# Two of four weight groups joined as three products of high and low parts

## The chip, the cores and the metric

The kernel runs on one core of a Trainium2 chip. Its time is the device time of one execution in microseconds (us), and kernels are compared by the median over several runs. The engines are TensorE (PE in the rows; its weight loads are PEld), VectorE (DVE), ScalarE (ACT), GpSimd (POOL) and SyncE (SP), which here only issues transfers. Each works through its own list of instructions in order and waits on semaphores.

## What is computed

One decoder layer in fp32 on 16 sequences of 100 tokens with 512 columns: windowed self-attention with 16 heads, cross-attention to a context of 128 columns, and a mixture of 32 experts with 4 chosen per token. The change lies in the output projection of the self-attention:

```python
x = attn.transpose(0, 2, 1, 3).reshape(b, t, G, H // G * D)      # G = 4 groups of 4 heads of 128
x = jnp.einsum('btgi,gio->btgo', x, out_w1).reshape(b, t, G * INTER)
return x @ out_w2
```

Both factors are weights, so the product of the two can be taken once: for each head, 128 rows of `out_w1[g]` times the 512 rows of `out_w2` that belong to group g give a joined weight of 128 x 512.

## The kernel before

The whole layer is one program, each engine's list written out by hand. Before the loop over the sequences, `join` makes the 16 joined weights, called heads below. Head n belongs to group n // 4. A head is four fp32 matmuls (line 405), with 128 columns of `w1` as the weights that stand in the array and 512 columns of `w2` moving through it, added up in one of the four PSUM banks `wb[n % 4]`.

The raw weights of a group are 128 x 4096 numbers, loaded in two halves of 1 MB. There are two places for them: groups 0 and 2 use `w_x`, groups 1 and 3 the upper half of `resid`. SyncE loads groups 0 and 1 at once; a load of group 2 or 3 waits until TensorE is done with the four heads that used its place (`s.wc_ps`). Between group 1 and group 2 in SyncE's list stand the query, key and value weights (1.8 MB) and the rows of sequences 1 to 7 (1.4 MB). After head 11, SyncE loads the weights of the cross-attention and the router (`ld_wx`, line 299) over group 2's place, and TensorE waits for these before its first loop step (`pe.wait_ge(s.ld_wx, 64)`).

A product of two fp32 matrices can also be made from three cheaper ones. Each factor is split into a high part, rounded to the format `fp32r`, and a low part, the rest; then high x high, high x low and low x high are added (`split_product`, lines 391 to 393). The loop multiplies the joined weights in this way already, as do the experts. So each finished head is split: ScalarE copies it from PSUM as its high part (`joined`, line 815, shown in the trace at the helper's line 809), and VectorE subtracts that from PSUM for the low part (line 1128). A bank of PSUM is free for head n once the low part of head n - 4 is made (`s.low`).

TensorE's order is: heads 0 to 7, transposes of the first normed rows (line 411), head 8, the compression of the first rows (lines 423 and 427), head 9, the queries of the first rows (line 434), heads 10 to 13, the first loop step with heads 14 and 15 in it. ScalarE and VectorE follow in the same order, with the work on the first rows in between; the key scale (line 1182) is the last of that work before the first step.

Of the kernel before, what the change touches and what calls it, by code (L numbers as in the profile page):

```python
# [7 lines left out]
NB, T, HID = 16, 100, 512  # L8
NH, D = 16, 128
# [5 lines left out]
P = 128  # L15
# [17 lines left out]
fp32, bf16 = mybir.dt.float32, mybir.dt.bfloat16  # L33
f32r = mybir.dt.float32r
i32, u32 = mybir.dt.int32, mybir.dt.uint32
ALU, ACT, AX = mybir.AluOpType, mybir.ActivationFunctionType, mybir.AxisListType

class Signals:

    def __init__(self, new):  # L40
        self.ld_x0, self.ld_x, self.ld_const, self.ld_w, self.ld_wx, self.ld_half0 = new("ld_x0 ld_x ld_const ld_w ld_wx ld_half0")
        self.ld_half1, self.ld_ctx, self.ld_gate, self.ld_up, self.ld_down = new("ld_half1 ld_ctx ld_gate ld_up ld_down")
        self.wqk, self.passed = new("wqk passed")
        self.wc_ps, self.high, self.low, self.oT_high = new("wc_ps high low oT_high")
        self.h3_st, = new("h3_st")
        self.ln1_stats, self.ln1_var, self.ln1_rstd, self.ln1_h, self.ln2_stats = new("ln1_stats ln1_var ln1_rstd ln1_h ln2_stats")
        self.ln2_var, self.ln2_rstd, self.ln2_h = new("ln2_var ln2_rstd ln2_h")
        self.ln3_stats, self.ln3_var, self.ln3_rstd, self.ln3_xc, self.ln3_g = new("ln3_stats ln3_var ln3_rstd ln3_xc ln3_g")
        self.ln3_h, self.ln3_base = new("ln3_h ln3_base")
        self.h1T_ps, self.h1T, self.hq_ps, self.hqT, self.kv_ps, self.kv = new("h1T_ps h1T hq_ps hqT kv_ps kv")  # L50
        self.v, self.q_ps, self.q_out, self.q_parts, self.q_rot, self.q_ssq = new("v q_ps q_out q_parts q_rot q_ssq")
        self.qk_var, self.qk_rstd = new("qk_var qk_rstd")
        self.k_parts, self.k_rot, self.k_scaled, self.kT_ps, self.kT, self.qT_ps = new("k_parts k_rot k_scaled kT_ps kT qT_ps")
        self.qT = new("qT")[0]
        self.s_ps, self.s_scaled, self.s_max, self.s_shift, self.s_sink = new("s_ps s_scaled s_max s_shift s_sink")
        self.p_exp, self.e_sink, self.p_sum, self.p_den, self.p_norm = new("p_exp e_sink p_sum p_den p_norm")
        self.pT_ps, self.pT, self.o_ps, self.oT, self.x1_ps, self.x1 = new("pT_ps pT o_ps oT x1_ps x1")
        self.h2T_ps, self.h2T, self.ck_ps, self.ck, self.cv_ps, self.cv = new("h2T_ps h2T ck_ps ck cv_ps cv")
        self.qp_ps, self.qp, self.sx_ps, self.sx, self.sx_max, self.sx_shift = new("qp_ps qp sx_ps sx sx_max sx_shift")
        self.px_exp, self.px_sum, self.px_norm, self.pxT_ps, self.pxT = new("px_exp px_sum px_norm pxT_ps pxT")  # L60
        self.oxT_ps, self.oxT, self.x2_ps, self.x2 = new("oxT_ps oxT x2_ps x2")
        self.h3T_ps, self.h3s, self.lg_ps, self.lg = new("h3T_ps h3s lg_ps lg")
        self.topi, self.topd, self.top_exp, self.top_w, self.onehot = new("topi topd top_exp top_w onehot")
        self.chosen, self.ohw, self.wd, self.hx_st = new("chosen ohw wd hx_st")
        self.rank_ps, self.rank, self.rank_used, self.slots, self.scat = new("rank_ps rank rank_used slots scat")
        self.sh_g, self.sh_u, self.sh_silu, self.sh_act, self.sh_y_ps, self.sh_y = new("sh_g sh_u sh_silu sh_act sh_y_ps sh_y")
        self.sh_st0, self.sh_st1, self.pad_st, self.sh_high, self.sh_low = new("sh_st0 sh_st1 pad_st sh_high sh_low")
        self.ix_ld, self.ix_T, self.idx, self.cnt = new("ix_ld ix_T idx cnt")


# [22 lines left out]
def build(nc, a, out):  # L93

    with ExitStack() as ctx:
# [4 lines left out]
        def place(name, shape, dt, at):  # L100

            return nc.alloc_sbuf_tensor_at(name, shape, dt, offset=base + 4 * at)
# [10 lines left out]
        s, m, o = Signals(semaphores("")), ExpertSignals(semaphores("m_")), LateSignals(semaphores("o_"))  # L113
# [5 lines left out]
        w_x_at = used[0]  # L119
# [5 lines left out]
        work_at = used[0]  # L125
# [33 lines left out]
        shtmp, prod = ckT, qpT  # L159
        cv, normw = (sb(n, [T, HID]) for n in ("cv", "normw"))  # L160

        at = WX + 4 * HXW
# [17 lines left out]
        region = used[0]  # L180
# [36 lines left out]
        shh, shl = ([place(f"sh{p}{i}", [P, QW], f32r, tiles[2 * i + j]) for i in range(6)] for j, p in enumerate("hl"))  # L217
# [19 lines left out]
        h3d = nc.dram_tensor("h3_columns", [P, NB, KC * T], fp32, kind="Internal").ap()  # L237

        half = [[t[:, 0:2048], t[:, 2048:4096]] for t in (w_x, resid[:, HID * NB // 2:HID * NB])]
        block = ctx.enter_context(nc.Block())  # L240

        split_order = ("sg", "h0", "su", "h1", "sd", "h2", "h3")
# [144 lines left out]
        def _(pe):  # L387
# [8 lines left out]
            def join(heads):  # L396

                for n in heads:
                    g, i = n // 4, n % 4
                    pe.wait_ge((s.ld_half0, s.ld_half1)[g % 2], 32 * (g // 2 + 1))  # L400
                    if n >= 4:
                        pe.wait_ge(s.low, n - 3)
                    for k in range(4):
                        w1, w2 = half[g % 2]
                        last = mm(wb[n % 4], w1[:, 512 * k + P * i:512 * k + P * (i + 1)],
                                  w2[:, 512 * k:512 * (k + 1)], start=k == 0, stop=k == 3)
                    last.then_inc(s.wc_ps, 1)

            def to_columns(dst, src, n=KC, w=P):
# [254 lines left out]
            def shared_outer(g):  # L664
                if g == 0:
                    pe.wait_ge(s.low, split_of("sd"))
                    pe.wait_ge(s.x2, NB)
                    pe.wait_ge(s.rank_used, NB)
                pe.wait_ge(s.sh_low, 4 * g + 4)
                for t in range(4):  # L670
                    if g > 0:
                        pe.wait_ge(s.sh_y, 4 * (g - 1) + t + 1)
                    for f in range(4):
                        n, c, w = (4 * g + f) % 6, slice(T * t, T * (t + 1)), slice(512 * f, 512 * (f + 1))
                        last = split_product(wb[t][0:T, :], shh[n][:, c], shl[n][:, c], w_sdh[:, w], w_sdl[:, w], f == 0, f == 3)
                    last.then_inc(s.sh_y_ps, 1)
# [128 lines left out]
        def _(act):  # L805
            fn = nc.scalar.activation

            def copy(dst, src):
                return fn(dst, src, ACT.Copy)  # L809

            def joined(heads):

                for n in heads:
                    act.wait_ge(s.wc_ps, n + 1)
                    copy(wch[:, 512 * n:512 * (n + 1)], wb[n % 4]).then_inc(s.high, 1)

            def ln1_columns(c, bank):
                act.wait_ge(s.h1T_ps, c + 1)
                act.wait_ge(s.kv_ps, c)
                copy(h1T[:, :], bank[:, 0:QW]).then_inc(s.h1T, 1)  # L820
# [122 lines left out]
                    act.wait_ge(s.x2_ps, b - 1)  # L943
                    copy(oxT[:, :], wb[1][:, 0:QW]).then_inc(s.oxT, 1)

            joined(range(0, 8))
            ln1_columns(0, qb[0])
            joined(range(8, 9))
            compressed(0, qb)
# [20 lines left out]
            def shared_inner(n):  # L970

                act.wait_ge(s.sh_g, n + 1)
                if n > 0:
                    act.wait_ge(s.sh_act, n)
                fn(shtmp[:, :], qb[n % 2][:, 0:QW], ACT.Silu).then_inc(s.sh_silu, 1)
                act.wait_ge(s.sh_act, n + 1)
                if n == 4:
                    act.wait_ge(s.ln3_base, NB)
                if n >= 6:
                    act.wait_ge(s.sh_y_ps, 4 * ((n - 6) // 4 + 1))  # L980
                copy(shh[n % 6][:, :], prod[:, :]).then_inc(s.sh_high, 1)

            def columns_out(c):

# [125 lines left out]
        def _(dve):  # L1110
# [13 lines left out]
            def joined(heads):  # L1124
                for n in heads:
                    w = slice(512 * n, 512 * (n + 1))
                    dve.wait_ge(s.high, n + 1)
                    tt(wcl[:, w], wb[n % 4], wch[:, w].bitcast(fp32), ALU.subtract).then_inc(s.low, 1)

            def row(c):  # L1130
                return resid[0:T, bass.ds(HID * c, HID)]
# [219 lines left out]
            wait_alone(dve, s.ld_x0, 16)  # L1351
            ln_stats(0, 0, s.ln1_stats, s.ln1_var)
            ln1_apply(0)
            joined(range(0, 9))
            rotate_keys(0)
            joined(range(9, 10))
            rotate(0)
# [14 lines left out]
            def shared_product(n):  # L1372

                dve.wait_ge(s.sh_silu, n + 1)
                dve.wait_ge(s.sh_u, n + 1)
                if n > 0:
                    dve.wait_ge(s.sh_low, n)
                tt(prod[:, :], shtmp[:, :], qb[2 + n % 2][:, 0:QW], ALU.mult).then_inc(s.sh_act, 1)  # L1378

            def shared_low(n):  # L1380
                dve.wait_ge(s.sh_high, n + 1)
                if n == 4:
                    dve.wait_ge(s.ln3_base, NB)
                if n >= 6:
                    dve.wait_ge(s.sh_y_ps, 4 * ((n - 6) // 4 + 1))
                tt(shl[n % 6][:, :], prod[:, :], shh[n % 6][:, :].bitcast(fp32), ALU.subtract).then_inc(s.sh_low, 1)  # L1386

            def shared_inner(n):
                shared_product(n)
# [283 lines left out]
```

## Time and profile before

| | |
|---|---|
| median of 3 runs | 1190.68 us |
| lowest and highest | 1186.55 and 1194.47 us |
| the profiled execution | 1187.81 us |
| its span, first to last instruction | 1185.9 us |
| TensorE busy | 96% of the span |
| VectorE, ScalarE, GpSimd busy | 68%, 50%, 29% |
| mean granted TensorE clock | 0.989 of full speed |

Times in the rows are us from the start of the span unless they say ns. A row of the timeline gives the start, the length and what ran, then in brackets how long the engine had been idle and what ended that. An fp32 matmul leaves two records, a product of `fp32r` parts one. A granted clock of 1.00 is 2.4 GHz, 0.50 is 1.2 GHz. Matmuls overlap, so the time of one is read from the distance between starts.

### The profile page before, as it was taken

The numbers are of one execution on the slowest core, as the hardware profiler recorded it, in microseconds if no ns is written. First come the engines' busy times: TensorE is split into PE (matmuls) and PEld (weight loads), VectorE is DVE, ScalarE is ACT, GpSimd is POOL, SyncE is SP. The second block draws the span as 40 slices with busy tenths as digits, with TensorE's granted clock in tenths as the row PEclk, the third lists the DMA queues.
The fourth block names the chain that finished last, engine by engine and source line by source line (L and its number), as shares of the span: only waits on it lengthen the run. The fifth ranks groups of instructions, "written<-read, shape, count | busy, mean of one in ns | idle before, by whom it ended". The sixth has DMA issues, their size and how long they took to land. (4 is left out here: it accounts for less than half of the span.)

```text
span 1185.9 us, 21051 instructions
## 1 busy us (share of the span) xinstructions
PE 1141.3 (96%) x7761; PEld 901.9 (76%) x7762; DVE 811.3 (68%) x1392; ACT 594.3 (50%) x1404; POOL 344.8 (29%) x279
## 2 busy tenths in 40 slices
PE   6989999999999999999999989999999999999995
PEld 3457677777767777776777666887889999999994
DVE  1255797889789878978987886643266666666662
ACT  1334554565455446545544644421146666666662
POOL 0011103211311221131123112222046666666643
PEclk9999999999999999999999989999999999999998
DMA  8450000000000000000000005042089999999974
GB/s 279 143 175 19 1 9 10 14 16 2 16 14 9 9 14 16 8 10 14 9 9 16 14 10 204 9 163 80 28 293 264 258 261 280 269 274 271 271 148 54
DMA packets 62598, 117.59 MB, mean 99 GB/s; under 512 B 10932, under 2 KB 14564, under 8 KB 62388
## 3 DMA queue, kind: packets, MB, share of 16 engines
q1 hardware_dynamic: 44820, 82.46, 20.6%
q0 software_dynamic: 17728, 34.44, 14.6%
q8 instruction: 33, 0.54, 0.2%
q14 instruction: 17, 0.14, 0.0%
HBM read 93.55 MB, written 28.13 MB: 103 GB/s over the span
## 5 line engine op out<-in xcount | busy, mean ns | idle before, releaser
L1503 POOL TENSOR_TENSOR rall<-qkv_var,phalf 100x17 f32<-100x17 f32 x16 | 49.1, 3071 | 404.4 <-DVE qkv_var L1177 404.4
L391 PE MATMUL QS<-xh,wh 128*128 128x256 f32 x512 | 147.2, 288 | 0.0
L392 PE MATMUL QS<-xl,wh 128*128 128x256 f32 x512 | 144.8, 283 | 0.0
L393 PE MATMUL QS<-xh,wl 128*128 128x256 f32 x512 | 144.8, 283 | 0.0
L1581 POOL DMA_INDIRECT out_rows<-work,idx x64 | 106.1, 1658 | 101.3 <-DMA out_rows<-work,idx 47.1
L391 PE MATMUL W<-wch,oth 128*100 128x512 f32 x256 | 105.1, 410 | 0.0
L392 PE MATMUL W<-wcl,oth 128*100 128x512 f32 x256 | 100.6, 393 | 0.0
L393 PE MATMUL W<-wch,otl 128*100 128x512 f32 x256 | 100.4, 392 | 0.0
L392 PEld LDWEIGHTS QS<-xl,wh 128*128 128x128 f32 x512 | 98.2, 192 | 1.2
L391 PEld LDWEIGHTS QS<-xh,wh 128*128 128x128 f32 x512 | 98.0, 191 | 1.2
L393 PEld LDWEIGHTS QS<-xh,wl 128*128 128x128 f32 x512 | 98.1, 192 | 0.0
L1448 DVE TENSOR_TENSOR wl<-raw,wh 128x2048 fp32r<-128x2048 f32 (+1 forms) x48 | 84.5, 1759 | 12.1 <-ACT wh L809 11.6
L1503 POOL TENSOR_TENSOR rstd<-var,phalf 100x1 f32<-100x1 f32 (+1 forms) x48 | 30.2, 630 | 178.2 <-DVE var L1138 121.0
L809 ACT ACTIVATE work<-W 128x400 f32<-128x400 f32 (+1 forms) x132 | 55.8, 507 | 31.8 <-PE W L593 31.7
L1472 DVE TENSOR_TENSOR work<-work,QS 128x256 f32<-128x256 f32 x64 | 26.8, 419 | 64.3 <-ACT work L1077 40.8
L809 ACT ACTIVATE wh<-raw 128x2048 fp32r<-128x2048 f32 (+1 forms) x48 | 70.8, 1474 | 0.0
L462 PEld LDWEIGHTS W<-h2T,w_x 128*128 128x128 f32 x512 | 59.6, 192 | 8.1 <-ACT h2T L809 5.0
L1533 POOL DMA_INDIRECT expert_lists<-tok,slot x56 | 57.2, 1022 | 16.3 <-issue 16.3
L462 PE MATMUL W<-h2T,w_x 128*128 128x100 f32 x512 | 59.4, 274 | 0.0
L809 ACT ACTIVATE work<-QS 100x400 f32<-100x400 f32 (+1 forms) x76 | 41.7, 616 | 33.7 <-DVE work L1169 23.3
L529 PE MATMUL W<-w_x,oxT 128*100 128x512 f32 x128 | 58.4, 599 | 0.0
L434 PE MATMUL QS<-w_up,hqT 128*100 128x512 f32 x128 | 57.5, 592 | 0.0
(225 smaller groups left out, 2863.3 us busy)
## 6 DMA issues: line engine op xcount, KB each, us to landing
raw<-in_w SPq DMA_DIRECT2D x24, 1024.0 KB
raw<-in_w SPq DMA_DIRECT2D x24, 512.0 KB
work<-in_w SPq DMA_DIRECT2D x8, 1024.0 KB
work<-in_w SPq DMA_DIRECT2D x8, 512.0 KB
hx_rows<-h3x SPq DMA_DIRECT2D x16, 212.5 KB
h_columns<-h3s SPq DMA_DIRECT2D x16, 200.0 KB, 1.9
h3T<-h_columns SPq DMA_DIRECT2D x4, 800.0 KB, 15.2
out_rows<-ytiles POOLq DMA_DIRECT2D x14, 200.0 KB, 2.5
```

The costliest lines, as they stand in the source:

```text
L391: mm(dst, ah, bh, start=start, stop=False)
L392: mm(dst, ah, bl, start=False, stop=False)
L393: return mm(dst, al, bh, start=False, stop=stop)
L434: mm(qb[i][0:T, :], hqT[:, :], w_up[:, 512 * i:512 * (i + 1)], start=True, stop=True).then_inc(s.q_ps, 1)
L462: last = mm(wb[1][:, T * i:T * (i + 1)], w_q[:, 512 * k + P * i:512 * k + P * (i + 1)], h2T[:, T * k:T * (k + 1)], start=k == 0, stop=k == ...
L529: last = mm(wb[3][0:T, :], oxT[:, T * k:T * (k + 1)], w_out[:, 512 * k:512 * (k + 1)], start=k == 0, stop=k == KC - 1)
L809: return fn(dst, src, ACT.Copy)
L1448: tt(wl[e % 2][:, c], slots_w[e % RING][:, c], wh[e % 2][:, c].bitcast(fp32), ALU.subtract).then_inc(m.wl, 1)
L1472: tt(ea[:, 256 * v:256 * (v + 1)], et[:, 256 * v:256 * (v + 1)], QS[:, 1280 + 512 * v:1536 + 512 * v], ALU.mult).then_inc(m.act, 1)
L1503: return nc.gpsimd.tensor_tensor(out=dst, in0=src, in1=phalf[:, 0:src.shape[1]], op=ALU.pow)
L1533: nc.gpsimd.indirect_dma_start(table, on_rows(slot[:, k:k + 1]), tok[:, :], None)\
L1581: nc.gpsimd.indirect_dma_start(out, on_rows(idx[:, NE * j + e:NE * j + e + 1]), Y[e % 2][:, 512 * j:512 * (j + 1)], None, compute_op=ALU.a ...
```

## The change

Groups 1 and 2 (heads 4 to 11) are joined as three products of parts. For each, ScalarE copies the two halves of the raw weights into new high parts (`join_weights`), VectorE subtracts them and writes the low parts over the raw weights, and TensorE waits for both low parts (`s.part_low`) before its first product of the group. Groups 0 and 3 are joined as before. The high parts of group 1 lie in `work`, those of group 2 in the places of heads 12 to 15 in `wch` and `wcl`, which are free until then. SyncE's order and waits are unchanged. Two semaphores of a later stage, `sh_high` and `sh_low`, are used for this too and renamed; their counts there start at 4 (these lines of the diff are left out).

```diff
+        join_high = {1: [place(f"join1h{i}", [P, 2048], f32r, work_at + 2048 * i) for i in range(2)],
+                     2: [place(f"join2h{i}", [P, 2048], f32r, wch_at + NH * HID * i + 512 * 12) for i in range(2)]}
+        join_low = {g: [place(f"join{g}l{i}", [P, 2048], f32r, at + 2048 * i) for i in range(2)]
+                    for g, at in ((1, region + HID * NB // 2), (2, w_x_at))}
...
+                    if g in join_high:
+                        pe.wait_ge(s.part_low, 2 * g)
                     for k in range(4):
                         w1, w2 = half[g % 2]
-                        last = mm(wb[n % 4], w1[:, 512 * k + P * i:512 * k + P * (i + 1)],
-                                  w2[:, 512 * k:512 * (k + 1)], start=k == 0, stop=k == 3)
+                        a, c = slice(512 * k + P * i, 512 * k + P * (i + 1)), slice(512 * k, 512 * (k + 1))
+                        if g in join_high:
+                            (h1w, h2w), (l1w, l2w) = join_high[g], join_low[g]
+                            last = split_product(wb[n % 4], h1w[:, a], l1w[:, a], h2w[:, c], l2w[:, c], k == 0, k == 3)
+                        else:
+                            last = mm(wb[n % 4], w1[:, a], w2[:, c], start=k == 0, stop=k == 3)
...
+            def join_weights(g):
+
+                act.wait_ge((s.ld_half0, s.ld_half1)[g % 2], 32 * (g // 2 + 1))
+                for i in range(2):
+                    copy(join_high[g][i][:, :], half[g % 2][i]).then_inc(s.part_high, 1)
...
-            joined(range(0, 8))
+            joined(range(0, 2))
+            join_weights(1)
+            joined(range(2, 6))
+            join_weights(2)
+            joined(range(6, 8))
             ln1_columns(0, qb[0])
...
+            def join_weights(g):
+                for i in range(2):
+                    dve.wait_ge(s.part_high, 2 * (g - 1) + i + 1)
+                    tt(join_low[g][i][:, :], half[g % 2][i], join_high[g][i][:, :].bitcast(fp32), ALU.subtract)\
+                        .then_inc(s.part_low, 1)
...
-            joined(range(0, 9))
+            joined(range(0, 2))
+            join_weights(1)
+            joined(range(2, 6))
+            join_weights(2)
+            joined(range(6, 9))
             rotate_keys(0)
```

This is ScalarE's list during the joins, before the change: `wch<-W` is the copy of a finished head, `h1T` the first transposed columns, `hqT` and `kvs` the results of the compression. A count at the end stands for that many rows.

```order
L809 ACTIVATE wch<-W 128x512 [waits wc_ps] x8
L809 ACTIVATE h1T<-QS 128x400 [waits kv_ps,h1T_ps]
L809 ACTIVATE wch<-W 128x512 [waits wc_ps]
L809 ACTIVATE hqT<-QS 128x100 [waits q_ps,hq_ps]
L809 ACTIVATE kvs<-QS 100x256 [waits k_rot,v,kv_ps]
```

And this is the same place with the change, where `join1h` and `join2h` are the high parts of groups 1 and 2 (the helper stands at line 820 there):

```order
L820 ACTIVATE wch<-W 128x512 [waits wc_ps] x2
L820 ACTIVATE join1h_173<-resid 128x2048 [waits ld_half1]
L820 ACTIVATE join1h_174<-resid 128x2048
L820 ACTIVATE wch<-W 128x512 [waits wc_ps] x4
L820 ACTIVATE join2h_175<-w_x 128x2048 [waits ld_half0]
L820 ACTIVATE join2h_176<-w_x 128x2048
L820 ACTIVATE wch<-W 128x512 [waits wc_ps] x2
L820 ACTIVATE h1T<-QS 128x400 [waits kv_ps,h1T_ps]
```

The eight copies that stood in one piece are now parted by two pairs of large copies, each pair behind a wait for a group's load; the copies of heads 6 and 7 and of the first columns stand behind the second wait.

TensorE's list from head 4 on, before the change, where each `L405` row with a wait is the first matmul of a head:

```order
L405 MATMUL W<-resid 128x512 [waits low,ld_half1]
L405 MATMUL W<-resid 128x512 x3
L405 MATMUL W<-resid 128x512 [waits low,ld_half1]
L405 MATMUL W<-resid 128x512 x3
L405 MATMUL W<-resid 128x512 [waits low,ld_half1]
```

And with the change, the start of head 4:

```order
L396 MATMUL W<-join1h_174,join1h_173 128x512 [waits part_low,low,ld_half1]
L397 MATMUL W<-join1l_178,join1h_173 128x512
L398 MATMUL W<-join1h_174,join1l_177 128x512
L396 MATMUL W<-join1h_174,join1h_173 128x512
L397 MATMUL W<-join1l_178,join1h_173 128x512
```

Where a head had four fp32 matmuls it now has twelve products of parts, and its first one waits for the low parts besides the load and the bank.

## Rows read from the trace of the kernel before

**Rows 1.** Page, part 1: busy us, share of span, instructions, by engine.
```profile
PE 1141.3 (96%) x7761; PEld 901.9 (76%) x7762; DVE 811.3 (68%) x1392; ACT 594.3 (50%) x1404; POOL 344.8 (29%) x279
```

**Rows 2.** Busy by stretch of the start: PE, PEld, DVE, ACT, POOL; PE clock; DMA share; GB/s.
```profile
30.00:40.00 10.00, 10.00 (x28) 4.63 (x27) 2.08 (x3) 2.19 (x4) 0.00 (x0) 1.00 0.73 208
...
60.00:70.00 10.00, 7.05 (x31) 3.74 (x30) 3.11 (x8) 2.50 (x7) 3.07 (x1) 1.00 1.03 374
```

**Rows 3.** Groups by form, 0 to 130 us: the join's matmuls of group 1 (and 3).
```profile
L405 PE MATMUL W<-resid 128*128 128x512 f32 x64 | 28.0, 593 | 0.0
```

**Rows 4.** Timeline of the joins: start, us, engine, line, operation, count [idle <- releaser].
```profile
8.97 15.67 PE L405 MATMUL W<-w_x 128*128 128x512 f32 x32 [8.97 <-DMA w_x<-in_out_w]
...
17.81 0.60 ACT L809 ACTIVATE wch<-W 128x512 fp32r<-128x512 f32 x1 [2.83 <-PE W L405]
...
21.24 0.60 ACT L809 ACTIVATE wch<-W 128x512 fp32r<-128x512 f32 x1 [2.84 <-PE W L405]
...
24.48 13.90 PE L405 MATMUL W<-resid 128*128 128x512 f32 x32
...
38.55 3.68 PE L405 MATMUL W<-w_x 128*128 128x512 f32 x8
...
58.40 7.03 PE L405 MATMUL W<-resid 128*128 128x512 f32 x16
```

**Rows 5.** Timeline of one expert, PE: products of high and low parts.
```profile
901.41 0.40 PE L391 MATMUL W<-wh,eh 128*128 128x512 f32 x1
...
904.16 0.28 PE L391 MATMUL QS<-xh,wh 128*128 128x256 f32 x1
904.27 0.28 PE L392 MATMUL QS<-xl,wh 128*128 128x256 f32 x1
```

**Rows 6.** Groups by form, 880 to 1180 us: splits of 2048 columns.
```profile
L1448 DVE TENSOR_TENSOR wl<-raw,wh 128x2048 fp32r<-128x2048 f32 x23 | 52.7, 2293 | 5.4 <-ACT wh L809 5.4
...
L809 ACT ACTIVATE wh<-raw 128x2048 fp32r<-128x2048 f32 x23 | 43.8, 1906 | 0.0
```

**Rows 7.** Timeline of one expert, ACT and then DVE: the same splits.
```profile
901.12 1.91 ACT L809 ACTIVATE wh<-work 128x2048 fp32r<-128x2048 f32 x1
902.92 0.37 ACT L1073 ACTIVATE work<-QS 128x256 f32<-128x256 f32 x1
...
903.06 2.29 DVE L1448 TENSOR_TENSOR wl<-work,wh 128x2048 fp32r<-128x2048 f32 x1 [0.23 <-ACT wh L809]
```

**Rows 8.** Timeline of SyncE's queue: second loads of groups 1 and 2 issued.
```profile
10.36 0.51 SPq L285 DMA_DIRECT2D resid<-in_out_w  x1
...
25.08 0.51 SPq L285 DMA_DIRECT2D w_x<-in_out_w  x1
```

**Rows 9.** Issues: KB, us from issue to landing; groups 1, 2, 3, then router weights.
```profile
resid<-in_out_w SPq DMA_DIRECT2D x1, 1024.0 KB, 8.2
...
w_x<-in_out_w SPq DMA_DIRECT2D x1, 1024.0 KB, 13.4
...
resid<-in_out_w SPq DMA_DIRECT2D x1, 1024.0 KB, 7.6
...
w_r<-in_routerT SPq DMA_DIRECT2D x1, 64.0 KB, 8.3
```

**Rows 10.** DMA around the landing of group 2 (columns as in Rows 2).
```profile
38.00:39.00 1.00, 1.00 (x6) 0.61 (x5) 0.00 (x0) 0.59 (x2) 0.00 (x0) 1.00 0.00 0
```

**Rows 11.** Timeline: last weight issue, the key scale, and PE's first step.
```profile
60.03 0.89 SPq L299 DMA_DIRECT2D w_r<-in_routerT  x1
...
63.71 0.35 DVE L1182 SCALAR_TENSOR_TENSOR kr<-kr,rall,wqk 100x128 f32<-100x128 f32 x1 [0.35 <-POOL rall L1503]
...
68.38 0.28 PE L541 MATMUL QS<-ident,kr 100*128 100x100 f32 x1 [2.95 <-issue]
```

**Rows 12.** PE after a wait in the last loop step, and its clock then.
```profile
701.15 2.91 PE L593 MATMUL W<-ident,work 100*100 100x100 f32 x16 [4.66 <-DVE work L1314]
...
698.50:705.30 6.80, 4.15 (x19) 3.50 (x20) 6.04 (x6) 2.01 (x4) 0.00 (x0) 0.50 0.00 0
```

More of the change, by code:

```diff
@@ L66, in __init__ @@
         self.sh_g, self.sh_u, self.sh_silu, self.sh_act, self.sh_y_ps, self.sh_y = new("sh_g sh_u sh_silu sh_act sh_y_ps sh_y")
-        self.sh_st0, self.sh_st1, self.pad_st, self.sh_high, self.sh_low = new("sh_st0 sh_st1 pad_st sh_high sh_low")
+        self.sh_st0, self.sh_st1, self.pad_st, self.part_high, self.part_low = new("sh_st0 sh_st1 pad_st part_high part_low")
         self.ix_ld, self.ix_T, self.idx, self.cnt = new("ix_ld ix_T idx cnt")
@@ L239, in build @@
         half = [[t[:, 0:2048], t[:, 2048:4096]] for t in (w_x, resid[:, HID * NB // 2:HID * NB])]
+        wch_at = region + NB * HID
+        join_high = {1: [place(f"join1h{i}", [P, 2048], f32r, work_at + 2048 * i) for i in range(2)],
+                     2: [place(f"join2h{i}", [P, 2048], f32r, wch_at + NH * HID * i + 512 * 12) for i in range(2)]}
+        join_low = {g: [place(f"join{g}l{i}", [P, 2048], f32r, at + 2048 * i) for i in range(2)]
+                    for g, at in ((1, region + HID * NB // 2), (2, w_x_at))}
         block = ctx.enter_context(nc.Block())
@@ L668, in shared_outer @@
                     pe.wait_ge(s.rank_used, NB)
-                pe.wait_ge(s.sh_low, 4 * g + 4)
+                pe.wait_ge(s.part_low, 4 + 4 * g + 4)
                 for t in range(4):
@@ L980, in shared_inner @@
                     act.wait_ge(s.sh_y_ps, 4 * ((n - 6) // 4 + 1))
-                copy(shh[n % 6][:, :], prod[:, :]).then_inc(s.sh_high, 1)
+                copy(shh[n % 6][:, :], prod[:, :]).then_inc(s.part_high, 1)
             def columns_out(c):
@@ L1376, in shared_product @@
                 if n > 0:
-                    dve.wait_ge(s.sh_low, n)
+                    dve.wait_ge(s.part_low, 4 + n)
                 tt(prod[:, :], shtmp[:, :], qb[2 + n % 2][:, 0:QW], ALU.mult).then_inc(s.sh_act, 1)
             def shared_low(n):
-                dve.wait_ge(s.sh_high, n + 1)
+                dve.wait_ge(s.part_high, 4 + n + 1)
                 if n == 4:
@@ L1385, in shared_low @@
                     dve.wait_ge(s.sh_y_ps, 4 * ((n - 6) // 4 + 1))
-                tt(shl[n % 6][:, :], prod[:, :], shh[n % 6][:, :].bitcast(fp32), ALU.subtract).then_inc(s.sh_low, 1)
+                tt(shl[n % 6][:, :], prod[:, :], shh[n % 6][:, :].bitcast(fp32), ALU.subtract).then_inc(s.part_low, 1)
             def shared_inner(n):
```

## The prediction

> **What bounds the kernel now.** I read the busy shares first, then the stretch in which the change lies, then its timeline in order. TensorE is busy 96% of the span [rows 1], and in the joins it is busy all the time (10.00 of 10 us, ScalarE 2.19, VectorE 2.08) [rows 2]. So a join's time is TensorE's time until it has to wait for something, and the other two engines have room. The timeline shows how regular it is: ScalarE takes a finished head every 3.43 us (17.81, then 21.24), so a head (4 fp32 matmuls, each with two records: 64 records for the 8 heads of groups 1 and 3) costs 3.43 us [rows 3, 4]. Heads 4 to 7 and the first transposes fill TensorE from 24.48 to 38.55, heads 8 to 11 with the first compression and queries from 38.55 to 58.40 [rows 4].
>
> What follows head 11 matters too. Its end lets SyncE load the cross-attention weights over group 2's place. The last of these, the router weights, is issued at 60.03 and lands 8.3 us later, at 68.33; TensorE, 2.95 us idle by then, starts its first step at 68.38 [rows 9, 11]. So the first step comes 9.98 us after head 11 ends: whatever moves the end of head 11 moves the rest of the kernel by as much. I find no later slack that takes it up, TensorE being 96% busy.
>
> **What the change removes and adds on TensorE.** Eight heads (4 to 11) of 4 fp32 matmuls become 12 products of high and low parts each. The trace has this very shape: in an expert, 12 products with 128 weight columns and 512 moving columns run from 901.41 to 904.16, 2.75 us, or 0.229 us each [rows 5]. A head therefore goes from 3.43 to 2.75 us, 0.68 us less, and four heads save 2.72 us. If nothing waited, eight would save 5.4 us. The Trainium skill ("TensorE: Matmul & The Clock Gate", section Back-to-back issue gap) gives about 131 ns for a matmul of 512 columns in a sustained stream; by it a head would be 1.57 us and group 2 would save 7.4 us (an estimate from that page). The trace contradicts it for this shape with 0.229 us, and I use the trace.
>
> **What it adds on ScalarE and VectorE.** Each of the two groups needs two copies of 128x2048 on ScalarE (1.91 us each; the next operation starts 1.80 after one starts) and two subtractions on VectorE (2.29 us each), and a subtraction starts at the end of its copy (903.03, 903.06) [rows 6, 7]. Neither can start before the group has landed. From the landing the chain is: 1.93 to the first subtraction, about 2.21 until the second can start (an estimate, 2.29 less the 0.1 by which neighbours overlap, as the copies do), 2.29 for the second, so 6.4 us before the first product of the group may start. Before the change TensorE could start at the landing itself.
>
> **Group 1.** Its second load is issued at 10.36 and lands 8.2 later, at 18.56; ScalarE has finished head 1 at 18.41 [rows 4, 8, 9]. The parts are ready at 18.6 + 6.4 = 25.0 to 25.1. TensorE wants to start head 4 at 24.48, so it loses 0.6, then gains 4 x 0.68, and ends head 7 near 36.1; with the transposes (14.07 - 4 x 3.43 = 0.35) it is free near 36.5, some 2.1 us earlier than before. Head 2's own copy waits on ScalarE behind the two big ones, from 21.24 to about 22.3, and its low part on VectorE until 25.1. Head 6 needs them only at about 30.6, so this costs nothing.
>
> **Group 2.** Here is the step that decides. Its load starts when head 3 ends, which the change doesn't move: the second half is issued at 25.08 and lands 13.4 us later, at 38.48 [rows 8, 9]. It is late because the residual rows and the weights of the queries and keys stand ahead of it in SyncE's queue; the same half takes 8.2 us in group 1 and 7.6 in group 3. The DMA engines confirm it: nothing moves any more between 38 and 39 us [rows 10]. Before, this was just hidden, since TensorE came to head 8 at 38.55. After, TensorE is free at 36.5 and the load is still not there, so the whole 2.1 us that group 1 gained are lost. Then the split begins: 38.5 + 6.4 to 6.5 = 45.0. Head 8 starts at 45.0 and not at 38.55: **6.45 us late**, after 8.5 us in which TensorE has nothing.
>
> Behind the waiting copy on ScalarE stand the copies of heads 6 and 7 and the first transposed columns; they need 0.6, 0.6 and 0.5 us (an estimate from the 0.60 of the same copy) after 42.2, so they are done by 44, ahead of TensorE. On VectorE the low parts of heads 6 and 7 come after 45.0; heads 10 and 11 ask for them, over 8 us later. All this costs nothing.
>
> **The clock.** The trace shows what an idle TensorE pays. In the last loop step it waits 4.66 us, starts at 701.15, and the granted clock of 698.5 to 705.3 is 0.50 (1.2 GHz), 4.15 us of it with work [rows 12]. At the start, after 8.97 idle, 32 records need 24.48 - 8.97 = 15.51 us, and the next 32 take 4 x 3.43 = 13.72, so the restart costs 1.79 us [rows 4]. After 8.5 us idle I expect the same at head 8. Bounds: 0 if the clock stays up; 3.4 if the restart has twice the slow work of the row at 701.15 (half of 4.15 is 2.1, so this is beyond it). I take 1.8, from the start, whose idle time is nearest.
>
> **The sum.** Head 8 late: +6.45. Four shorter heads: -2.72. Restart at half clock: +1.8. Together **+5.5 us** at the end of head 11 (63.9), with everything after it moved by as much. Two things could hold up the first step further. The key scale, now done at 64.06 against 68.38 [rows 11], moves with the queries, which lie behind heads 8 and 9 and before the gains of heads 10 and 11, so by about 6.9; it keeps some 2.9 of its 4.3 us. Heads 12 and 13 keep their 7.03 us [rows 4] and fit into the 9.98 us after head 11 as before. So the profiled execution, 1187.81 us, would be 1193.3. That execution was 2.87 below the median of the three runs (1190.68), and these spread over 8 us; the prediction is for the median: 1190.7 + 5.5 = **1196.2 us**.
>
> **The rivals.**
> 1. *The clock stays up.* For it: after the 2.95 us of idle time at 68.38 nothing in the rows shows a slow restart. Against: [rows 4, 12], with idle times nearer to 8.5. Then +6.45 - 2.72 = +3.7: 1194.4.
> 2. *The clock costs more*, a restart twice as slow as the start's (3.4) and a second fall at a wait that moved. Then +6.45 - 2.72 + 3.4 + 1.8 = +8.9: 1199.6.
> 3. *Group 2 lands early, and the kernel gets faster.* If its second half took group 3's 7.6 us, it would land at 32.7, the parts would be ready at 39.2, the idle time would be only 2.7 us, and the sum 0.65 - 2.72 = -2.1: 1188.6. It decides from a landing before 38.48 - 3.73 = 34.75. Against it: what stands ahead of this load in the queue is the same as before, and its 13.4 us are measured with it.
> 4. *The products run closer.* 256-column products start 0.11 us apart (904.16, 904.27) [rows 5]; at 0.12 for the 512-column ones the four heads of group 2 would save 8.0, the sum being +6.45 - 8.0 + 1.8 = +0.3: 1191.0. This is the direction of the skill's figure above. The row of this shape is against it.
> 5. *A wait that I do not see* (a split slowed by both engines on the same memory, the key scale taking over the first step): +12 or more, 1203 and up.
>
> **How the numbers follow.** Forecast 0.66; clock stays up 0.12; clock costs more 0.09; early landing 0.05; closer products 0.02; unseen wait 0.06. The forecast's own range, with restarts of 0 to 3.4, is 1194.4 to 1197.8 before the scatter of the runs (4 us to either side). The range takes in rivals 1 to 3: **1189 to 1203**. About 1% (12 us) is what a measurement of this kernel can tell from no change. Faster by more than that would need more than all eight heads' gain: 0.02. Slower needs rival 5 or rival 2 with more: 0.06. Within 1%: 0.92.
>
> **What the changed profile would show.** TensorE's 512-column products of heads 4 to 11 at 0.229 us; two splits per group of 1.9 and 2.3 us; head 4 near 25.1; TensorE idle from about 36.5 to 45.0, with the splits of group 2 starting at the landing near 38.5; a clock of 0.50 behind it; the first step near 73.9 instead of 68.4. I am wrong if group 2 lands well before 38, if no idle stretch of some 8 us shows, or if the first step moves and the end does not move with it.

## The result, and the profile after

| | runs | median us | lowest to highest | ratio to before, same chip (95%) |
|---|---|---|---|---|
| before | 4 | 1189.85 | 1186.55 to 1194.47 | |
| changed | 4 | 1203.75 | 1200.54 to 1212.57 | 1.010 [1.0065, 1.0134] |
| before, later | 32 | 1193.10 | 1187.87 to 1207.52 | |
| changed, later | 12 | 1197.93 | 1194.43 to 1214.16 | 1.0050 [1.0029, 1.0070] |

The change makes the kernel slower. The forecast was 1196.2 us, 5.5 more than before. The first four runs gave 13.9 more, 0.75 us above the upper end of the range; twelve later ones gave 4.8 more by the medians and 6.0 by the ratio (3.5 to 8.3 by its interval). The medians are of all runs and the ratios leave out those over 1.5% above the fastest of their kernel, so a ratio need not be the quotient of the medians. The profile of the first measurement is one of its slower executions (1206.86 us, span 1205.0 against 1185.9), so it shows both the step that the prediction describes and something else, far behind it.

First the place of the change. TensorE's timeline of the changed kernel (start, us, engine, line, operation, count, idle time before and what ended it); `join1h`, `join1l`, `join2h`, `join2l` are the high and low parts of groups 1 and 2:

```profile
8.83 16.76 PE L417 MATMUL W<-w_x 128*128 128x512 f32 x32 [8.83 <-DMA w_x<-in_out_w]
...
25.83 0.47 PE L396 MATMUL W<-join1h,join1h 128*128 128x512 f32 x1 [0.24 <-DVE join1l L1154]
...
37.07 0.51 PE L422 MATMUL QS<-ident,work 100*128 100x100 f32 x4
45.07 0.77 PE L396 MATMUL W<-join2h,join2h 128*128 128x512 f32 x1 [7.49 <-DVE join2l L1154]
45.63 0.63 PE L397 MATMUL W<-join2l,join2h 128*128 128x512 f32 x1
46.06 0.63 PE L398 MATMUL W<-join2h,join2l 128*128 128x512 f32 x1
...
63.88 7.03 PE L417 MATMUL W<-resid 128*128 128x512 f32 x16
73.94 0.28 PE L552 MATMUL QS<-ident,kr 100*128 100x100 f32 x1 [3.03 <-DMA w_r<-in_routerT]
```

TensorE is done with group 1 and the transposes by 37.6 and then has nothing for 7.49 us; head 8 starts at 45.07 (38.55 in [rows 4]), head 12 at 63.88 (58.40), the first step at 73.94 (68.38 in [rows 11]). Why it waits stands in the rows of SyncE's queue (the issue, and below it KB and us to landing), ScalarE and VectorE of the same kernel:

```profile
26.03 0.51 SPq L290 DMA_DIRECT2D w_x<-in_out_w  x1
...
w_x<-in_out_w SPq DMA_DIRECT2D x1, 1024.0 KB, 12.4
...
38.49 3.71 ACT L820 ACTIVATE join2h<-w_x 128x2048 fp32r<-128x2048 f32 x2 [6.22 <-DMA w_x<-in_out_w]
...
40.43 4.49 DVE L1154 TENSOR_TENSOR join2l<-w_x,join2h 128x2048 fp32r<-128x2048 f32 x2 [7.44 <-ACT join2h L820]
```

The load's second half lands at 38.4, ScalarE splits from 38.49, VectorE from 40.43 to 44.92: the idle time runs to the landing and then through the split. The same by stretch (columns as in [rows 2]), with the granted clock in the column before the DMA share:

```profile
37.60:41.70 4.10, 0.00 (x0) 0.00 (x0) 1.27 (x1) 3.21 (x2) 0.00 (x0) 1.00 0.75 246
41.70:45.00 3.30, 0.00 (x0) 0.00 (x0) 3.30 (x3) 1.86 (x4) 0.00 (x0) 0.50 0.88 336
45.00:48.60 3.60, 3.53 (x9) 2.81 (x10) 1.12 (x2) 0.00 (x0) 0.00 (x0) 0.51 0.02 5
48.60:52.00 3.40, 3.40 (x22) 2.87 (x20) 0.69 (x1) 0.85 (x2) 0.00 (x0) 1.00 0.00 0
```

The clock falls to 0.50 (1.2 GHz) during the wait, and the first 3.6 us of group 2 run at it: 9 products there, 22 in the next 3.4 us.

The first step's delay then stays. Matching rows of VectorE's residual additions, before and after, are 5.5 us apart in every loop step up to 680 us. This is one of them, before and then after:

```profile
308.10 0.69 DVE L1334 TENSOR_TENSOR resid<-resid,W 100x512 f32 x1 [2.53 <-PE W L393]
```

```profile
313.65 0.69 DVE L1361 TENSOR_TENSOR resid<-resid,W 100x512 f32 x1 [2.54 <-PE W L398]
```

What the later part of this one execution adds is another matter. Behind the loop, at the last product of the router, the clock fell in both kernels, for 6.8 us before (from 736.0) and 10.2 us after (from 741.5), and the experts come 6.7 later instead of 5.5. And from expert 16 on GpSimd, which adds the experts' rows to the output by indirect DMA, falls behind:

```profile
1036.47 1.64 POOL L1612 DMA_INDIRECT out_rows<-work,idx  x1 [5.58 <-DMA out_rows<-work,idx]
1038.41 2.37 POOL L1612 DMA_INDIRECT out_rows<-work,idx  x1 [0.31 <-issue]
1041.09 2.97 POOL L1603 DMA_INDIRECT work<-hx_rows,idx  x1 [0.30 <-issue]
...
1049.24 1.63 POOL L1612 DMA_INDIRECT out_rows<-work,idx  x1 [3.83 <-DMA out_rows<-work,idx]
...
1195.23 1.56 POOL L1612 DMA_INDIRECT out_rows<-work,idx  x1 [0.30 <-issue]
```

A scatter waits 5.58 us for an earlier one to land, the next issues take 2.4 and 3.0 us, and GpSimd doesn't catch up. (Scatters wait for earlier ones in the profile of before too, 16 times and up to 4.58 us, and GpSimd doesn't fall behind there.) In the changed kernel its gathers come late too, so that TensorE waits for them (0.85 us at 1112.83, 1.42 at 1123.83); the last expert is 10.8 us late. The last scatter starts at 1195.23, against 1176.02 in the profile of before: 19.2 us, of which 5.55 come from the joins, 1.15 arise between the loop and the first expert, where the clock was low for longer, 4.1 in the waits for gathers and 8.4 in the scatters behind the last expert.

### The profile page after: what moved, and what is told of

It reads as the page before. It is cut to its first block and busy times, and to the rows that moved or that the text cites. A ratio compares the mean times of both kernels' runs of the same rounds, so it can differ in the third digit from the quotient of the medians.

```text
span 1205.0 us, 21123 instructions
## 1 busy us (share of the span) xinstructions
PE 1142.4 (95%) x7793; PEld 911.8 (76%) x7794; DVE 819.7 (68%) x1396; ACT 602.6 (50%) x1408; POOL 356.5 (30%) x279
## 5 line engine op out<-in xcount | busy, mean ns | idle before, releaser
L1612 POOL DMA_INDIRECT out_rows<-work,idx x64 | 117.7, 1839 | 103.1 <-ACT work L1079 46.8
L1564 POOL DMA_INDIRECT expert_lists<-tok,slot x56 | 57.4, 1024 | 16.3 <-issue 16.3
```

The lines of the kernel that those rows point to most:

```text
L1564: nc.gpsimd.indirect_dma_start(table, on_rows(slot[:, k:k + 1]), tok[:, :], None)\
L1612: nc.gpsimd.indirect_dma_start(out, on_rows(idx[:, NE * j + e:NE * j + e + 1]), Y[e % 2][:, 512 * j:512 * (j + 1)], None, compute_op=ALU.a ...
```

## The experiments

My theory: the loss is the idle time at head 8, because group 2's load lands at 38.5 whatever TensorE does and 6.4 us of splitting stand behind it, and it is passed on whole; the remainder of the first measurement is not the change. The rivals: the splits themselves or the three products cost something elsewhere; the clock is the main price; the falling behind of the scatters is a consequence of the change. Beside each run stands its ratio to the runs of the kernel before on the same chip, with its 95% interval. Line numbers move by a few from kernel to kernel.

**The changed kernel again, many times.** No edit.

> The changed kernel once more, to see how its times spread. The first four executions lay 13.9 us above the kernel before by the medians, of which the profile shows 5.55 at the first step, about 1 near 740 us and the rest behind expert 15. Theory S (the start is all that the change does, the rest is chance in the scatters of the expert stage): the first step is 5.5 later again, and over more executions the medians differ by 5 to 8 us. Theory L (a later start of the loop is paid a second time in the expert stage): the medians differ by 12 to 15 us again, and the scatters fall behind in this profile too.

1197.93 us (12 runs), 1.0050 [1.0029, 1.0070]. Its profile (1196.06 us, 1.9 below the median) has the step and not the falling behind:

```profile
45.43 0.77 PE L396 MATMUL W<-join2h,join2h 128*128 128x512 f32 x1 [7.33 <-DVE join2l L1154]
...
74.35 0.28 PE L552 MATMUL QS<-ident,kr 100*128 100x100 f32 x1 [2.93 <-DMA w_r<-in_routerT]
```

The first step is 5.97 later than before, the loop by the same 6.0, the experts by a constant 7.4 up to the last. So the last 8 us of the first measurement are not in every execution of the changed kernel. Both kernels spread by 20 us, from 1194 to 1214 here and from 1188 to 1208 before.

**Group 1 alone, and group 2 alone in parts.**

```diff
-                    if g in join_high:
+                    if g == 1:      (the other kernel: if g == 2)
...
-            join_weights(2)         (the other kernel: join_weights(1))
```

> Only group 1 is joined by parts; group 2 as before. TensorE is done with head 7 near 36.5 and then waits for the load of group 2, which lands near 38.5. S and L alike: head 8 starts within 0.3 us of before, so the first step moves by no more than 0.5 us, and the time by no more than 3 us; 2.1 us of TensorE's time are gained and lost. If the split itself did harm, it would be 3 us or more slower.

> Only group 2 is joined by parts. Head 8 starts near 45.0, 6.4 us later than before, four heads are 0.68 us shorter and the restart at half clock costs 1.8: the first step moves by +5.5 us, as with both groups. S: 5 to 8 us slower than before. L: 12 to 15 us slower.

Group 1 alone: 1194.69 us, 1.0004 [0.9975, 1.0034]. Group 2 alone: 1200.69, 1.0078 [1.0048, 1.0108]. TensorE in the first, then in the second:

```profile
38.44 3.70 PE L417 MATMUL W<-w_x 128*128 128x512 f32 x8 [0.32 <-DMA w_x<-in_out_w]
...
68.42 0.28 PE L552 MATMUL QS<-ident,kr 100*128 100x100 f32 x1 [3.09 <-issue]
```

```profile
45.22 0.77 PE L396 MATMUL W<-join2h,join2h 128*128 128x512 f32 x1 [5.11 <-DVE join2l L1152]
...
74.20 0.28 PE L552 MATMUL QS<-ident,kr 100*128 100x100 f32 x1 [3.03 <-DMA w_r<-in_routerT]
```

With group 1 split, TensorE reaches head 8 early and has to wait for the load (only 0.32 us in this execution, whose first four heads ran longer, so that head 4 started at 26.36), and the first step stands at 68.42 as before: the four shorter heads bring nothing. With group 2 split, head 8 starts at 45.2 whether group 1 gained time or not, and the first step is 5.8 late. The whole loss sits in group 2: nothing of it shows with group 1 alone. (The profile of group 2 alone, 1210.22 us, also has scatters that fall behind: the experts' delay grows from 7.3 to 17.3 us. That of group 1 alone, 1193.76 us, doesn't.)

**A wait of half the length, with nothing else.** All heads are fp32 matmuls as before; head 8 waits for the two high copies of group 2, which nothing reads.

```diff
+                    if g == 2:
+                        pe.wait_ge(s.part_high, 2)
```

> All joins as fp32 matmuls as before; ScalarE makes the two high copies of group 2 (nothing uses them) and head 8 waits for the second. Head 8 starts near 42.3, 3.7 us late, and with the restart at half clock the first step moves by 3.7 to 5.5 us. This is the delay without the products. S: 4 to 7 us slower than before. L: 10 us or more, as with the change. A theory that blames the products of parts themselves would have this kernel at no more than 4 us.

1197.70 us, 1.0042 [1.0018, 1.0065]. TensorE, and the stretches with a low clock:

```profile
42.66 5.37 PE L417 MATMUL W<-w_x 128*128 128x512 f32 x8 [3.91 <-ACT join2h L820]
...
64.19 7.03 PE L417 MATMUL W<-resid 128*128 128x512 f32 x16
74.01 0.40 PE L552 MATMUL QS<-ident,kr 100*128 100x100 f32 x1 [2.79 <-issue]
```

```profile
43.10:46.50 3.40, 3.40 (x5) 1.35 (x4) 1.22 (x2) 0.78 (x2) 0.00 (x0) 0.52 0.75 288
73.80:80.60 6.80, 6.59 (x37) 6.52 (x38) 0.72 (x2) 2.46 (x6) 0.56 (x1) 0.51 0.28 113
```

Head 8 is 4.11 late and the first step 5.63. From head 8 to head 12 it took 21.53 us instead of 19.85, so the restart at half clock costs 1.68; from head 12 to the first step it took 0.16 less than before. So a wait at this place, with no split product in the kernel, is passed on whole and costs its restart on top: the loss does not need the products. A second fall, at the first step itself, and a third 41 us later made the loop of this profile 10.4 late; they are taken up below.

**The wait kept, the clock held up.** 42 products of 100x400 bf16 columns whose result nobody reads fill TensorE between the transposes and head 8.

```diff
             ln1_columns(0, qb[0])
+            for i in range(42):
+                mm(qb[3][0:T, 0:QW], identb[:, :], mask4[:, :], start=True, stop=True)
             join(range(8, 9))
```

> The changed kernel with 42 small products of constants (100x400, nothing reads them) on TensorE between the first transposes and head 8, so that it is busy while group 2 loads and is split. If the fall of the clock costs what the prediction put (1.8 us), heads 8 to 11 now run at full clock, head 8 still starts near 45.1, head 11 ends 1.8 earlier than with the change, and the first step is 3.7 to 3.8 us later than before and not 5.5. If the clock is not the cause of the 5.5, the first step stays where it was.

1196.72 us, 0.9995 [0.9954, 1.0037], too wide to tell 3.7 us from nothing; the trace tells it:

```profile
36.43 7.27 PE L649 MATMUL QS<-mask,identb 100*100 100x400 bf16 x42
...
44.87 0.47 PE L396 MATMUL W<-join2h,join2h 128*128 128x512 f32 x1 [1.16 <-DVE join2l L1156]
...
62.05 7.03 PE L417 MATMUL W<-resid 128*128 128x512 f32 x16
71.90 0.28 PE L552 MATMUL QS<-ident,kr 100*128 100x100 f32 x1 [2.82 <-DMA w_r<-in_routerT]
```

```profile
45.00:48.60 3.60, 3.60 (x21) 3.10 (x22) 0.99 (x3) 0.60 (x1) 0.00 (x0) 1.00 0.00 0
```

21 products instead of 9 in the same stretch, and the first step 3.52 late instead of 5.56. From head 8 to head 12 it took 17.18 us instead of 18.81: the clock is 1.6 us of the loss. The other 0.4 of the 2.0 lie elsewhere (head 8 started 0.2 earlier, and from head 12 to the first step it took 0.2 less); the wait is the rest.

**Why the load is late.** The residual rows (1400 KB) that stand ahead of group 2 in SyncE's queue are issued behind it; the last run below does the same to the kernel before.

```diff
-                if g == 1:
+                if g == 2:
                     sp.dma_start(rv[:, 1:NB // 2, :], xv[:, 1:NB // 2, :]).then_inc(s.ld_x, 16)
```

> The changed kernel, but the rows of sequences 1 to 7 (1.4 MB) are loaded after group 2 and not ahead of it; they are needed only near 67 us. If the late landing of group 2 (38.5) comes from what stands ahead in the queue, it lands near 33.5, its parts are ready near 40, TensorE is idle for about 2.5 us and not 8, and the first step is 1 to 2 us earlier than before. The time: 0 to 3 us faster than before. If the landing stays near 38, nothing changes against the changed kernel.

> The kernel before with the rows of sequences 1 to 7 loaded after group 2: a control for the run with both. Group 2 lands 5 us earlier, but TensorE comes to head 8 no earlier than 38.2, so the first step and the time stay within 2 us of before.

The changed kernel with the rows behind: 1194.16 us, 0.9953 [0.9914, 0.9992]; before with the rows behind: 1194.59, 0.9977 [0.9936, 1.0017]. The first of them in the trace (load, ScalarE, TensorE, stretch):

```profile
w_x<-in_out_w SPq DMA_DIRECT2D x1, 1024.0 KB, 7.4
...
32.63 3.72 ACT L820 ACTIVATE join2h<-w_x 128x2048 fp32r<-128x2048 f32 x2 [0.66 <-DMA w_x<-in_out_w]
...
39.22 0.52 PE L396 MATMUL W<-join2h,join2h 128*128 128x512 f32 x1 [1.94 <-DVE join2l L1154]
...
58.00 7.03 PE L417 MATMUL W<-resid 128*128 128x512 f32 x16
68.22 0.28 PE L552 MATMUL QS<-ident,kr 100*128 100x100 f32 x1 [3.20 <-DMA w_r<-in_routerT]
...
39.70:43.10 3.40, 3.40 (x10) 2.64 (x9) 0.57 (x1) 0.00 (x0) 0.00 (x0) 0.53 1.05 331
```

The load takes 7.4 us instead of 12.4, so it was late because of what was queued ahead. Head 8 starts at 39.22, 5.9 us earlier than in the changed kernel. Yet the first step is only 0.16 before that of the kernel before: the clock fell behind the remaining wait of 1.94 us, and 3.4 us at 0.53 eat most of what the shorter heads gain. The interval of the first kernel ends just below 1 and that of the second holds 1, but they overlap: the two can't be told from each other.

**No wait at all.** Group 2 gets a place of its own (where heads 12 to 15 come later), is loaded right behind group 1 instead of after head 3, ahead of the weights of the queries and the rows, and is split after head 3's copy.

```diff
-                if g >= 2:
-                    sp.wait_ge(s.wc_ps, 4 * (g - 1))
-                h, done = half[g % 2], (s.ld_half0, s.ld_half1)[g % 2]
+                if g == 3:
+                    sp.wait_ge(s.wc_ps, 8)
+                h, done = place_of(g), loaded_by(g)[0]
...
-            joined(range(2, 6))
+            joined(range(2, 4))
             join_weights(2)
```

> The changed kernel with group 2's raw weights in the places of heads 12 to 15, so that their load needs no wait and is issued right after group 1's; the parts are made after head 3's copy, the high ones in the place of group 0. Both splits then lie beside joins of earlier heads. TensorE goes from head 7 to head 8 without a pause (near 37.6), and head 11 ends near 55. The first step comes 3 to 4 us earlier than before, and the kernel is 2 to 5 us faster than before. If two splits in a row hold up the heads' copies and so the banks, it is less than 2.

1188.83 us against 1195.35 (35 runs), 0.9930 [0.9893, 0.9967]: the lowest median and ratio of all versions that do the whole work. Its profile is one of its three slowest executions (1199.85 us; scatters fall behind in it too), so only the part ahead of the experts is read. TensorE and the splits, and one stretch:

```profile
28.15 4.49 DVE L1157 TENSOR_TENSOR join2l<-raw,join2h 128x2048 fp32r<-128x2048 f32 x2 [1.12 <-ACT join2h L823]
...
37.17 0.51 PE L425 MATMUL QS<-ident,work 100*128 100x100 f32 x4
37.46 0.48 PE L399 MATMUL W<-join2h,join2h 128*128 128x512 f32 x1
...
64.74 0.28 PE L555 MATMUL QS<-ident,kr 100*128 100x100 f32 x1 [2.97 <-DMA w_r<-in_routerT]
...
65.70:69.00 3.30, 3.30 (x21) 3.21 (x19) 0.22 (x1) 1.61 (x4) 0.56 (x1) 0.50 0.42 160
```

The parts are ready at 32.6, head 8 follows the transposes without a pause, and the first step comes at 64.74, 3.64 earlier than before and 9.2 earlier than with the change as it was made. Both splits and all the products are in this kernel, so they do not cost the time elsewhere either. But behind its wait of 2.97 us the clock fell, and the loop of this execution is only 2.0 us ahead of the profile of before (the residual addition above stands at 306.12). Both 3.6 and 2.0 us lie outside the interval (0.33 to 1.07%, 3.9 to 12.8 us). The profile of before is of one of the faster executions of its kernel (see below), which makes the gain look smaller than it is against the median; that this is the whole difference is not shown.

**Does the change make the scatters fall behind?** The 64 scatters of the experts' rows are left out of both kernels (the experts' part of the output isn't added).

> The kernel before without the 64 scatters that add the experts' rows to the output (GpSimd only counts on; that part of the output is left out). With the next run it tells what the difference is when no scatter can fall behind. If the scatters cause the spread of the runs, the times of this kernel lie within about 4 us of each other and not 20; the expert stage still runs at TensorE's 9.37 us for an expert.

> The changed kernel without the same scatters. Theory S: it is 5 to 7.5 us slower than the run before it in this job, by the medians (5.5 at the first step, up to 2 by the clock later on), with little spread. Theory L, by which a late start is paid again in the expert stage's scatters: 5 to 7.5 here as well, but 12 to 15 with the scatters, which the repeated run has not borne out. If 10 us or more remain here, something else than the scatters adds to the start.

Before: 1190.22 us, 0.9976 [0.9957, 0.9995]; changed: 1193.24, 1.0018 [0.9996, 1.0040]. The difference is 3.0 us by the medians, 5.0 by the ratios, 4.6 by the lowest runs (1185.02, 1189.63). Without any scatters the loss is about what it is with them in the repeat, so the scatters don't make it. The highest runs (1192.54 before, 1198.17 changed) lie within 5 us of the medians, which fits far outliers that come from scatters, but on this chip only one of 23 runs with scatters was one (1208.28).

The loss by medians is below the 5.6 to 6.3 us that the changed profiles show at the first step. The interval of the repeat holds both, but the profile of before without scatters shows something that would lower it:

```profile
68.58 0.40 PE L541 MATMUL QS<-ident,kr 100*128 100x100 f32 x1 [2.90 <-issue]
...
67.80:74.60 6.80, 6.01 (x35) 5.96 (x36) 0.90 (x3) 2.47 (x6) 0.56 (x1) 0.50 0.46 181
```

Here the clock fell at the first step's own wait of 2.90 us and once more 40 us later, and the loop stands 6.26 us behind that of the profile of before, as far as that of the changed kernel without scatters (6.32): these two executions differ by nothing (1191.77 and 1191.61 us). The profile with which the prediction worked has a wait of 2.95 us there and no fall. Of the twelve runs, four lie at 1185.0 to 1185.6 and eight at 1189.8 to 1192.5, as if this happened in some and not in others. The granted clocks of the whole runs fit that: 0.991 to 0.992 in the four, 0.986 to 0.989 in the eight. So do those of the kernel before in the repeat: the seven of its 32 runs with 0.990 took 1187.87 to 1189.41 us, the 17 between 1192 and 1196.1 us had 0.982 to 0.986. Where the clock fell in a run without a profile isn't recorded. In the three profiles of the changed kernel, with its fall at 42 us, there was none at the first step.

**Filling that wait.** 16 dummy products ahead of the first step, in the kernel before and in the version with its own place:

```diff
+            for i in range(16):
+                mm(qb[3][0:T, 0:QW], identb[:, :], mask4[:, :], start=True, stop=True)
             pe.wait_ge(s.low, 14)
```

> The kernel before with 16 small products of constants (100x400, nothing reads them) on TensorE in the 2.95 us in which it waits for the last weights ahead of the first step. Three profiles of other variants that leave the start's length alone show the clock at 0.50 right behind this wait, and the loop 3.6 to 5.4 us later by it; the profile of the kernel before does not. If this wait puts a fall of the clock into many executions of the kernel before, which the changed kernel doesn't have (its fall comes at head 8), then filling it makes the median 2 to 4 us lower and takes the times just above the lowest group away. If the wait is harmless, nothing changes.

> The variant with group 2 in its own place, with the same 16 products in the wait ahead of the first step. Its profile showed a fall of the clock there (from 65.8) that took 1.4 to 1.8 of the 3.64 us gained. The first step comes 3 to 4 us earlier than before and the first step's end does too; the time is 1 to 3 us below that variant's, 8 to 10 below the kernel before.

Before: 1191.33 us, 0.9991 [0.9963, 1.0019]; own place: 1193.12, 0.9978 [0.9942, 1.0014], in two groups of runs (five at 1186.09 to 1187.12, seven at 1192.8 to 1197.5). In both profiles the fall at the first step is gone, and another stays about 40 us later, behind a wait of 2.43 us for the key scale. No gain can be told in either (the median of the first is 3.1 us lower, but its interval holds 1). The two groups of the second are not told apart by the clock (0.985 to 0.989 and 0.983 to 0.987); its profile, one of the upper group (1195.61 us), has its loop 2.2 us ahead of before and its last scatter 8.1 behind, so there it was the scatters.

## Why the prediction was right, and where it wasn't

- **Sign and mechanism: right.** The loss is the idle time at head 8, at the predicted place. Group 1's gain is lost to the load (group 1 alone: first step at 68.42), group 2's landing and split set head 8 (45.22 with group 2 alone, and the first step 5.8 us late), and a wait alone does the same.
- **Head 4** started at 25.83 and not at 25.0 to 25.1: this execution's first four heads took 16.76 us instead of 15.67, so that TensorE came there later, and it waited only 0.24. TensorE was free at 37.6 instead of 36.5, and idle for 7.49 us instead of 8.5. That changed nothing further on, because head 8 waits for the load.
- **The landing** (38.48 predicted, 38.4 measured), **the split** (6.4 to 6.5 us; 38.49 to 44.92) and **head 8** (45.0; 45.07): right.
- **The products**: 0.23 us each at the full clock, as [rows 5] had it, 0.43 at half. Rival 4, which needs 0.12, falls with that. The Trainium skill ("TensorE: Matmul & The Clock Gate", Back-to-back issue gap) gives about 131 ns for a sustained stream and about 216 ns for isolated ones; the trace is near the second.
- **The restart**: 1.8 predicted. From head 8 to head 12 it took 18.81 us, against 19.85 - 2.72 = 17.13 without a restart, so 1.68. With the clock held up the first step came 3.52 late; rival 1 had said 3.7. The second fall that rival 2 adds is at the first step of none of the three profiles of the changed kernel.
- **The first step**: 73.9 predicted, 73.94 measured; the key scale ended 6.7 later (6.9 predicted) and did not take over.
- **Rival 3** (load lands early): its landing at 32.7 and its parts at 39.2 came out so when the rows were moved (32.6 and 39.1), but its -2.1 did not. I had priced the restart at nothing for a wait of 2.7 us; the slow clock came behind a wait of 1.94 us. From head 8 to head 12 it took 18.78 us against 17.13, so its sum lacks 1.65, which leaves a gain of 0.4 at head 12; from there to the first step it took 0.24 longer than before, and 0.16 is left.
- **What was mis-sized** is "the scatter of the runs (4 us to either side)". From three runs that spread over 8 us I took the median as the kernel's time. In the first measurement it moved by 14, and 1203.75 lies just outside 1189 to 1203. In the one execution with a profile scatters fell behind; of the other three only their granted clocks are known (0.977 to 0.980, where eleven of the twelve later runs have 0.980 to 0.987). That the scatters made the four runs as slow as they were is thus not shown. The repeat, 4.8 us by the medians and 6.0 by the ratio, agrees with the sum of 5.5. The sum itself was made against one execution in which the clock did not fall at 68 us; three other profiles in which the first step comes within 0.7 us of 68.4 (group 1 alone, rows late only, before without scatters) show such a fall, and a later one, and have their loops 4.9 to 6.3 us behind it. An execution of the kernel before that pays this leaves little of the 5.5 us. That the medians come out 4.8 apart would fit executions of both kinds, and the granted clocks speak for both; but the interval is too wide to need this.
- **Rival 5** put 0.06 on an unseen wait, at the splits or the key scale. A wait that I had not seen there was, but on GpSimd, 960 us later, and not in every execution.

What stays open: why a scatter lands late in one execution and not in another, and whether the joins' delay makes it likelier. It was seen in the profiles of the changed kernel, of group 2 alone and of both versions with a place of their own (the earliest of all), and not in those of the repeat, of the clock held up and of the rows behind, so a later start of the experts isn't needed for it.

## What to carry to other kernels

A cheaper product on the busiest engine pays only as far as its operands come earlier. Look up when each load lands, not when it is needed now: a load that was hidden by 0.07 us becomes the bound, and every step put between landing and use is then paid in full. Here the wait went away when the load had a place of its own and stood ahead of transfers that were not yet needed, with the same products. A kernel whose single executions differ by more than the effect needs a dozen runs of each version before a median means anything.

## What the runs showed of the hardware

- The clock can fall after a short wait, and need not: it was 0.53 behind 1.94 us of idle time (rows late), 0.50 behind 2.90 (before without scatters), and 1.00 behind 2.95 (before), 3.03 (changed) and 3.20 (rows late, at its first step). A fall of 3.4 us at the first step put the loop back by 1.6 (group 1 alone), one of 6.8 by 2.8 (before without scatters).
- A 512-column product of parts starts 0.23 us after the one before it at a clock of 1.00 and 0.43 at 0.50.
- The same 1024 KB load landed 13.4 us after its issue behind 1400 KB of rows and 7.4 us with them behind it.
- In one execution GpSimd's chain was behind from a scatter that waited 5.58 us for an earlier landing to the end, 160 us later. Issues of scatters, 1.6 us by the median, took up to 3.2 us in it; in the profile of before none took over 2.15 us.
